# The fourth token group goes through sorted expert tiles, and results are scattered to token order

**Trace summary.** How to read it: one execution, slowest core, us unless ns; L and a number is a source line. 1 busy time by engine, 2 the same in 40 slices (tenths; PEclk the granted TensorE clock), 3 DMA queues, 4 the chain that set the end, 5 groups by cost and what they waited for, 6 DMA issues and landing times. The chain is left out here.

```text
span 377.3 us, 7112 instructions
## 1 busy us (share of the span) xinstructions
PE 343.3 (91%) x2105; PEld 197.9 (52%) x2106; DVE 241.5 (64%) x728; ACT 237.7 (63%) x424; POOL 166.8 (44%) x167
## 2 busy tenths in 40 slices
PE   8889999999999999998999899999899998811995
PEld 7566643444444454553553543579799963400441
DVE  0347548777737779888877764478989743403574
ACT  2576566777777667677676557367788875203561
POOL 5499997000007656268578376003332007771000
PEclk9999999999999999999999999699999999955899
DMA  7659911710056673345443011214342245310001
GB/s 222 184 145 412 400 37 58 192 31 2 0 131 172 158 149 71 84 114 171 111 133 68 2 42 52 63 42 119 97 127 80 59 131 144 85 49 21 30 28 56
DMA packets 47231, 40.27 MB, mean 107 GB/s; under 512 B 7010, under 2 KB 41426, under 8 KB 47066
## 3 DMA queue, kind: packets, MB, share of 16 engines
q1 hardware_dynamic: 44600, 35.99, 34.0%
q0 software_dynamic: 1568, 3.18, 2.9%
q10 hardware_dynamic: 1026, 0.65, 0.6%
HBM read 28.14 MB, written 11.67 MB: 105 GB/s over the span
## 5 line engine op out<-in xcount | busy, mean ns | idle before, releaser
L725 DVE SCALAR_TENSOR_TENSOR l<-bank,h 128x512 f16<-128x512 f32 x118 | 80.3, 683 | 21.5 <-ACT h L713 16.4
L701 ACT ACTIVATE bank<-bank,b1f 128x512 f32<-128x512 f32 x80 | 52.8, 660 | 63.4 <-PE bank L618 51.6
L667 PE MATMUL bank<-h,w 128*128 128x512 f32 x160 | 83.5, 604 | 0.0
L794 POOL TENSOR_TENSOR acc<-acc,tmp 128x512 f32<-128x512 f32 x32 | 43.0, 1342 | 70.0 <-DVE tmp L772 57.3
L701 ACT ACTIVATE h<-bank,b1f 128x512 f32<-128x512 f32 x80 | 55.0, 687 | 21.6 <-remote 10.5
L713 ACT ACTIVATE h<-bank 128x512 f16<-128x512 f32 x108 | 64.2, 595 | 3.7 <-PE bank L657 1.2
L616 PE MATMUL bank<-xh,whl 128*128 128x512 f16 x128 | 48.6, 379 | 1.2 <-DVE l L725 1.1
L618 PE MATMUL bank<-xh,whl 128*128 128x512 f16 x128 | 48.5, 379 | 0.0
L617 PE MATMUL bank<-xl,whl 128*128 128x512 f16 x128 | 48.5, 379 | 0.0
L772 DVE SCALAR_TENSOR_TENSOR tmp<-bank,b2T,Gs 128x512 f32<-128x512 f32 x28 | 20.9, 746 | 36.7 <-remote 20.5
L694 ACT ACTIVATE bank<-bank,b1f 128x256 f32<-128x256 f32 x76 | 30.9, 444 | 16.7 <-PE bank L595 14.7
(11 more groups left out here) (220 smaller groups left out, 662.3 us busy)
## 6 DMA issues: line engine op xcount, KB each, us to landing
Gs<-gates SPq DMA_DIRECT2D x40, 256.0 KB, 5.2
wraw<-in_w SPq DMA_DIRECT2D x16, 512.0 KB, 3.7
sorted_in<-zer SPq DMA_DIRECT2D x14, 448.0 KB, 6.3
wraw<-sorted_in SPq DMA_DIRECT2D x19, 128.0 KB, 2.2
sorted_out<-yo SPq DMA_DIRECT2D x19, 128.0 KB, 1.8
first<-in_xtm SPq DMA_DIRECT2D x1, 1024.0 KB, 8.9
mg<-in_gbc SPq DMA_DIRECT2D x8, 128.0 KB
w<-in_w SPq DMA_DIRECT2D x8, 128.0 KB, 2.3
```

The costliest lines, as they stand in the source:

```text
L667: pe.matmul(o[:, :], w2[:, e, j * 128:j * 128 + 128], h32[:, nfull[u] % NH, :], start=(c == 0), stop=(c == 3))\
L701: act.activation(o, bank[u % 4][:, :], ACT.Gelu if layer else ACT.Gelu_apprx_tanh, bias=b1f[layer][:, e * 4 + c:e * 4 + c + 1], scale=1.0 ...
L725: dve.scalar_tensor_tensor(l16[:, slot(u), :], bank[u % 4][:, :], HS, h16[:, slot(u), :], ALU.mult, ALU.subtract).then_inc(s_lo, 1)
L794: eng.tensor_tensor(a, a, tmp[:, i % NTMP, :], ALU.add).then_inc(s_acc, 1)
```

**Timings so far.**

| what | value |
|---|---|
| time, median of 3 runs | 374.22 us (374.13 to 379.57) |
| the profiled execution's own time | 379.17 us |
| its span, first to last instruction | 377.3 us |
| mean granted TensorE clock | 0.961 of full speed |
| busy: TensorE, VectorE, ScalarE, GpSimd | 343.3, 241.5, 237.7, 166.8 us |
| tiles of the first three groups | about 238 to 304 us |
| dense pass of group 4 | about 302 to 374 us |
| the 24 gathers on GpSimd | 311.6 to 341.5 us |

**Task.**

```python
xn = (x - mu) * rsqrt(var + eps) * gamma + beta
probs = softmax(xn @ gate_w)
w, idx = top_k(probs, 2); w = w / sum(w)
cw = sum(w[..., None] * one_hot(idx, 8), axis=2)
h = gelu(einsum('bld,edh->eblh', xn, w1) + b1)
out_e = einsum('eblh,ehd->ebld', h, w2) + b2
output = einsum('ble,ebld->bld', cw, out_e) + residual
```

**Modification.** Group 4 is now sorted as well, into a buffer of its own (`late_in`), and makes 15 tiles of 128 rows behind the 19 tiles of 256. The dense pass of layer 1, its gates and its second copy of the weights are gone. Every sorted row carries two more half-precision columns, which hold the number of its place in token order (twice the token, plus which of its two choices). When a tile is finished, GpSimd scatters its rows by this number into `sorted_out`, one indirect DMA for 128 rows, and no gathers are left: each group's results are read back with one plain DMA, weighed, transposed and added. The rows of a padding place carry a number of 1 << 20, and a minimum with a spare place of their own keeps them apart. `h32` (free once layer 0 is done) holds the results of eight tiles instead of three, four tile loads can be under way instead of three, and group 4's steps take the same positions as the middle groups'.

```diff
+NB = 512 * 2 // 128 + E - 1
+NBP = (NB + 1) // 2
+NTP = NTL + NBP
+RW = 2 * D + 2
...
-NY = 3
+NXR = 4
+NY = 8
...
-PLACE = [LATE, MID, MID, {"s1": 5.5, "s2": 7.5, "lg": 17.6, "d": 17.2, "top": 17.8, "e": 19.0, "w": 21.5}]
+LAST = dict(MID)
+LAST.update({"scatter": 3.4})
+PLACE = [LATE, MID, MID, LAST]
...
-    out += [(1, e, 3, None) for e in range(E)]
...
-SHARE, SHARE0, SHARE1 = 0.75, 1.0, 1.0
+SHARE, SHARE0, SHARE1 = 0.75, 1.0, 0.75
...
-    UNITS += [("dense", s, c) for s in range(NS0, NS0 + E) for c in range(4)]
+    UNITS += [("late", j, 0) for j in range(NB)]
...
-        WP = [MO + AT["weigh"] + 1.7 * i for i in range(TA)]
+        WP = [UD + 8.6 + 0.62 * i for i in range(TA)] + [NU + LAG + 4.0 + 0.1 * i for i in range(4)]
...
+                if kind == "late":
+                    q = (NTL + v // 2) % NX
+                    r = tile_number(pe, "pe", NTL + v)
+                    pe.wait_ge(t_xl, NTL + v // 2 + 1)
+                    bank_read(pe, u - 4)
+                    a = xt[:, q, (v % 2) * 128:(v % 2) * 128 + 128]
+                    b_ = xt[:, q, TS + (v % 2) * 128:TS + (v % 2) * 128 + 128]
+                    for k in range(4):
+                        w_h, w_l = expert_weights(r, k * 128), expert_weights(r, 1024 + k * 128)
+                        oo = o[:, k * 128:k * 128 + 128]
+                        pe.matmul(oo, w_h, a, start=True, stop=False)
+                        pe.matmul(oo, w_h, b_, start=False, stop=False)
+                        last = pe.matmul(oo, w_l, a, start=False, stop=True)
+                    last.then_inc(s_m1, 1)
+                    return
...
+                if kind == "late":
+                    r = tile_number(pe, "pe", NTL + v)
+                    for k in range(4):
+                        w_h, w_l = expert_weights(r, 512 + k * 128), expert_weights(r, 1536 + k * 128)
+                        a, b_ = h16[:, slot(u), k * 128:k * 128 + 128], l16[:, slot(u), k * 128:k * 128 + 128]
+                        pe.matmul(o[:, 0:D], a, w_h, start=(k == 0), stop=False)
+                        pe.matmul(o[:, 0:D], a, w_l, start=False, stop=False)
+                        last = pe.matmul(o[:, 0:D], b_, w_h, start=False, stop=(k == 3))
+                    last.then_inc(s_m2, 1)
+                    return
...
+                if kind == "late":
+                    for k in range(4):
+                        last = act.activation(bank[u % 4][:, k * 128:k * 128 + 128], bank[u % 4][:, k * 128:k * 128 + 128],
+                                              ACT.Gelu, bias=b1f[1][:, k:k + 4 * (E - 1) + 1][:, bass.ds(r, 1)],
                                               scale=1.0 / (WS * XS))
                     last.then_inc(s_g, 1)
                     return
...
-                pool.indirect_dma_start(scx, bass.IndirectOffsetOnAxis(idx[:, k, i:i + 1], 0), xs[:, i, :], None)\
+                pool.indirect_dma_start(scx if g < GA else scl, bass.IndirectOffsetOnAxis(idx[:, k, i:i + 1], 0),
+                                        xs[:, k, i % 4, :], None)\
                     .then_inc(t_sc, 16)
...
+                if i == NTL:
+                    sp.wait_ge(t_sc, 16 * 2 * NT)
+                if i >= NXR:
+                    sp.wait_ge(t_xl, i - NXR + 1)
...
             def evac_x(eng):
...
+                own = 8 * NG + ZC + 2 * i
+                eng.tensor_tensor(ixy[:, 2 * i:2 * i + 2].unsqueeze(2), xrd[:, i % NXR, :, :], dstc[:, own:own + 2].unsqueeze(2), ALU.min)
...
-            def sp_out(sp):
-                sp.wait_ge(t_yo, i + 1)
-                sp.dma_start(scy[i * TS:i * TS + TS, :].rearrange("(z p) d -> p z d", p=128),
-                             yo[:, i % NY, :].rearrange("p (z d) -> p z d", z=2)).then_inc(t_ys[i % NY], 16)
...
+        def to_tokens(i, z, ready):
+            def fn(pool):
+                pool.wait_ge(t_yo, ready)
+                pool.indirect_dma_start(scy, bass.IndirectOffsetOnAxis(ixy[:, 2 * i + z:2 * i + z + 1].bitcast(U32), 0),
+                                        yo[:, i % NY, z * D:z * D + D], None).then_inc(t_ys[i % NY], 16)
+            return fn
...
-        def gather(i, k):
-            n = 2 * i + k
...
-                pool.indirect_dma_start(yg[:, n, :], None, scy, bass.IndirectOffsetOnAxis(idx2[:, k, i:i + 1], 0))\
-                    .then_inc(t_yg[i], 16)
-            return fn
...
+        def collect(g):
+            def fn(sp):
+                if g == 0:
+                    sp.wait_ge(s_m2, US)
+                if g in (0, GA):
+                    returned(sp, NTL if g == 0 else NTP)
+                sp.dma_start(yg[:, 8 * g:8 * g + 8, :].rearrange("p (t k) d -> p t (k d)", t=4),
+                             scy[1024 * g:1024 * g + 1024, :].rearrange("(t p k) d -> p t (k d)", t=4, p=128)).then_inc(t_yg[g], 16)
+            return fn
+
+        for g in range(NG):
+            at("sp", UD + LAG + 3.0 + 0.1 * g if g < GA else NU + LAG + 2.0, collect(g))
```

More of the change, by code:

```diff
@@ L140, in unit0 @@
     def unit0(s):
-        return 4 * s if s < NS0 else UD + 4 * (s - NS0)
-    RES = [("dense", s) for s in range(NS0)] + [("tile", i) for i in range(NTL)] + [("dense", s) for s in range(NS0, NS0 + E)]
+        return 4 * s
+    RES = [("dense", s) for s in range(NS0)] + [("tile", i) for i in range(NTL)] + [("late", j) for j in range(NB)]
     res_of = {x: q for q, x in enumerate(RES)}
@@ L148, in last_unit @@
         kind, v = RES[q]
-        return unit0(v) + 3 if kind == "dense" else US + 2 * v + 1
+        return unit0(v) + 3 if kind == "dense" else US + 2 * v + 1 if kind == "tile" else UD + v
     with ExitStack() as ctx:
@@ L317, in build_adaln_ffn @@
         s_w16 = sem("s_w16")
-        s_w2b = [sem(f"s_w2b{e}") for e in range(E)]
-        s_w2f = sem("s_w2f")
         t_rk = sem("t_rk")
         t_ix = sem("t_ix")
-        t_pl = sem("t_pl")
+        t_tl = sem("t_tl")
+        t_zd = sem("t_zd")
         t_te = sem("t_te")
@@ L326, in build_adaln_ffn @@
         t_sc = sem("t_sc")
-        t_xr = [sem(f"t_xr{i}") for i in range(NX)]
+        t_xr = [sem(f"t_xr{i}") for i in range(NXR)]
         t_tr = sem("t_tr")
@@ L331, in build_adaln_ffn @@
         t_ys = [sem(f"t_ys{i}") for i in range(NY)]
-        t_yg = [sem(f"t_yg{i}") for i in range(TA)]
+        t_yg = [sem(f"t_yg{g}") for g in range(NG)]
         t_mo1 = sem("t_mo1")
@@ L341, in build_adaln_ffn @@
         s_scr1 = [sem(f"s_scr1_{g}") for g in range(NG)]
-        s_gtb = [sem(f"s_gtb{i}") for i in range(GA)]
+        s_gtb = [sem(f"s_gtb{i}") for i in range(NG)]
         s_out = sem("s_out")
@@ L430, in is_split @@
             kind, v, c = UNITS[u]
-            return kind == "tile" or c not in FULL[STEPS[v][0]]
+            return kind != "dense" or c not in FULL[0]
         SPLIT = [is_split(u) for u in range(NU)]
@@ L469, in build_adaln_ffn @@
         kept = sorted(range(ND), key=lambda s: (STEPS[s][2], s))
-        for s in range(NS0 + E):
+        for s in range(NS0):
             if s >= ND:
@@ L597, in fn @@
                     return
[L598 to L611, removed]
+                if kind == "late":
[13 more added lines that the diff above has]
+                    return
+                _, e, g, k = STEPS[v]
+                if c == 0:
+                    pe.wait_ge(s_w, k + 1)
+                    pe.wait_ge(p_x, 2 * g + 2)
+                a = xh[:, g // 2, (g % 2) * 512:(g % 2) * 512 + 512]
+                b_ = xl[:, g // 2, (g % 2) * 512:(g % 2) * 512 + 512]
+                w_h = wh[:, k, c * 128:c * 128 + 128]
+                w_l = wl[:, k, c * 128:c * 128 + 128]
                 if u >= 4:
@@ L686, in fn @@
             def fn(act):
-                if kind == "tile":
-                    r = tile_number(act, "act", v)
+                if kind != "dense":
+                    r = tile_number(act, "act", v if kind == "tile" else NTL + v)
                 act.wait_ge(s_m1, u + 1)
@@ L814, in add_b2 @@
             return fn
-        for g in range(GA):
+        for g in range(NG):
             at("dve", BP[g] + 0.02, add_b2(g))
@@ L826, in build_adaln_ffn @@
                 continue
-            if i + 1 in done0.values() or (kind == "y" and v >= NS0):
+            if i + 1 in done0.values():
                 at("dve", pos + 0.05, add(i, kind, v))
@@ L1023, in build_adaln_ffn @@
         at("act", -101, act_loads)
-        for name in ("bias", "gw1", "fgc", "iota8", "sort", "lang"):
+        for name in ("bias", "gw1", "fgc", "iota8", "sort", "lang", "dst"):
             load_sem(name)
@@ L1045, in fn, with pool_spare @@
                 if i == 0:
-                    sp.wait_ge(t_zm, 3)
-                sp.dma_start(zr[i, :, :], zer[:, :].bitcast(F16)).then_inc(t_z, 16)
-            return fn
+                    sp.wait_ge(t_zd, 1)
+                if i < NZ:
+                    sp.dma_start(zr[i, :, :], zer[:, :].bitcast(F16)).then_inc(t_z, 16)
+                    return
+                r0 = (i - NZ) * 128 * ZC
```

(109 more changed lines are left out.)

234 lines of the change are left out of this document (106 added, 128 removed).

**After the run.** Slower: a run takes 5.6% more time than it did.

| what | before | after |
|---|---|---|
| time, median of 10 runs beside each other | 377.63 us (374.13 to 379.57) | 398.42 us (395.77 to 400.49) |
| ratio to before | | 1.0557 [1.0511, 1.0602] |
| span of the profiled execution | 377.3 us | 399.1 us |
| granted TensorE clock | 0.961 | 0.933 |
| 256-row tiles, first to last result copy | 250.2 to 307.1 us (56.9) | 255.0 to 344.5 us (89.5) |

The kernel became 5.6% slower. Of the 21.8 us between the two spans, 4.8 come before the first tile's result, 32.6 in the stage of the 256-row tiles, and the end, counted to the end of the span, gives 15.6 back (70.2 us behind the last tile before, 54.6 after).

What follows compares the result with a forecast made beforehand. The prediction replaced the last dense stage by late tiles priced on ScalarE and VectorE plus an end chain: 302 + 3 tile stage + 30 late tiles + 10 chain + 3 store + 2 beyond the span = 350 us, 338 to 364 in 8 of 10.

Steps and rivals of the forecast that it cites:

- 302 us: First term of the sum: the time up to the old dense stage, which starts at 301.71 us on the chain.
- 72.7 us off for the dense stage: Kernel's last stage, group 4's dense pass from 301.71 to 374.4 us: the change removes it whole, gathers included.
- its hole from 331 to 349 us: Inside the dense stage: TensorE busy 2.66 of 18 us at half clock while 24 row gathers went out on GpSimd.
- 3 us for the tile stage: 256-row tile stage: added scatters and sorting on GpSimd nearly fit beside the tiles, VectorE has little left; 3 us more.
- 0.95 us each: GpSimd's time per scatter, some 0.95 us, for 38 plus 15 scatters, with 8 more for sorting.
- I take 30 us: Stretch of 15 late 128-row tiles, with the weighing of twelve earlier token tiles at 0.63 us each: 30 us.
- 1.3 to 2.2 us: Each late tile on ScalarE, four gelus and three copies in four: 1.3 to 2.2 us; VectorE 1.4 us.
- The end chain: Kernel's end: last scatter, landing, read-back, weighing, transposes and adding, about 10 us as an estimate.
- the rival: Every indirect GpSimd transfer starves the engines: 53 scatters cost about 45 us, time 395 us; slower overall given 0.06.
- slower: Outcome for the whole kernel, given 0.06, against 0.87 for faster by over 2% and 0.07 for within 2%.

**Why the forecast of a faster kernel was wrong.**

The change was forecast at 350 us (338 to 364); it measured 398.42, against 377.63 for the kernel before beside it.

**Main cause.** The change replaces 24 indexed transfers on GpSimd by 61 new ones, and indexed transfers that followed one another on GpSimd kept TensorE, VectorE and ScalarE from issuing: beside a row of eleven of them TensorE was busy 3.76 of 13 us, VectorE 1.68 and ScalarE 0.31. With all 61 (53 result scatters, and eight that sort group 4) made plain transfers from the same engine, the changed kernel took 375.62 us, 1.0043 of the kernel before: practically the whole net loss of 5.6% is theirs. With only the 53 made plain it took 383.48 us (1.024). So some 12 us belong to the 53 and some 7 to the eight, each to within about 4 us, working from the ratios with their intervals and a time of before of about 373 us. Extra indexed scatters in the old kernel, 38 of them writing to memory that nobody reads, made it 2.8% slower by themselves (1.028 [1.0191, 1.0369]). It is neither the queue nor the bytes: the plain stores went through the same queue, with the same 2752 packets and 5.63 MB, as the scatters. Nor is it that they stand close: 13 plain stores from GpSimd at 0.53 us each left TensorE busy 13.92 of 14 us. Whether it is the index itself, the scattered places that it names, or GpSimd's longer work on it isn't separated.

This is why the kernel got slower, but not all of why the forecast missed: without the 61 indexed transfers it still stood 26 us above 350. By the trace of that run, 5 us of these lie in where the tile stage ends: the forecast took 302 us, but in the kernel before the last tile's result came at 307.1; 3 are a later first tile (253.3 against 250.2 us); 7 are the tile stage, which took 10 us more and not 3; and 11 are the late tiles, which took 41 us from the last large tile and not 30.

**What the removed stage was worth: smaller than it looked.** The forecast took 72.7 us off for the dense stage and noted its hole from 331 to 349 us beside the 24 gathers. The cause of the hole it placed in the gathers, rightly: with plain loads in their place the old kernel took 356.13 us (0.9508), and the hole closed (TensorE busy 18.00 of 18 us). But that also says that from the last tile to the end of the span the old kernel needs 49.4 us without the hole, in place of 70.2. The new late tiles and end chain take 55.1 us (320.2 to 375.3) even with plain transfers in place of all 61. So the exchange of stages gains nothing by itself. Its one gain was to be rid of the hole, and it made holes of the same kind elsewhere.

**The step that failed first: "3 us for the tile stage".** The forecast allowed the 256-row tiles 3 us more for all that was added to them. It counted the scatters as time on GpSimd (0.95 us each, which held: 0.97) and asked whether GpSimd and VectorE had room. They had. The stage grew by 32.6 us (56.9 to 89.5) on TensorE's side. Of this 13.9 us went away with the 53 plain stores, and 8.7 more with the eight plain sorting stores. The last 10 us (66.9 against 56.9) have no run of their own. The trace of the run without indexed transfers shows 6.5 of them between the 4th and the 10th tile (27.4 us against 20.9), where group 4's conditioning and sorting steps now stand. In that stretch TensorE's longest wait is 1.89 us, of the transposes of group 4's rows for VectorE's copy of a tile's rows; that these steps cost the 10 us is argued, not isolated.

**The second: "I take 30 us" for the late tiles.** From the last large tile to the last late one took 40.5 us (344.5 to 385.0). The forecast priced a late tile by ScalarE and VectorE, 1.3 to 2.2 us, and TensorE at nothing. ScalarE's price held (a 128-column gelu took 343 ns; it was busy 17.09 of 40 us), but it doesn't set the pace. TensorE does for a good part: the 24 matmuls of a late tile use 16 weight addresses computed at run time, 0.124 us from one to the next, and with constant addresses in the kernel without the 61 indexed transfers the stage of 15 tiles fell from 39.8 to 31.8 us. The same weights are addressed as often for a 128-row tile as for a 256-row one, so halving the tile halves the work, not the address computations.

**What held.** The end chain, from the last late tile over its scatter and the read-back to the last addition, was put at about 10 us; it took 11 (385.0 to 396.3). The chain of waits of the changed kernel near its end (start, us, step):

```profile
384.32 0.96 POOL sorted_out L1941
...
385.60 2.22 DMA sorted_out<-h,ixy
...
387.95 4.40 DMA whl<-sorted_out
...
395.57 0.69 DVE acc L830
```

A scatter, its landing, and one read-back of 4.40 us make up most of it.

**The weight given to the rival.** The forecast named this mechanism, indirect transfers on GpSimd that starve the other engines, as the strongest way to a slower kernel, at 395 us, and gave "slower" a chance of 0.06. It had evidence for more: the only place in the old trace with two dozen indexed transfers in a row was also its only large hole, with TensorE, VectorE and ScalarE idle together. (Eight in a row, earlier in that trace, had done nothing.) That 395 us came near the measured 398.42 was luck: the rival's price, 20 us per 24 gathers or 45 us for the 53 scatters, was too high, as 38 scatters spread over the tile stage cost the old kernel 12 us and the 61 cost the new one about 19; the longer late tiles and tile stage made up for it.

**What to carry to other kernels.**

Before a stage with a hole is replaced, find what the hole is due to by making the suspected operation plain in the old kernel, even if its results are then of no use; here that showed 5% to be gained, and the replacement carried the cause along. Price an indexed transfer on GpSimd by what it does to the other engines while it runs, not by its 0.96 us on GpSimd: 0.3 us of the kernel's time each, for 38 added to the old tile stage. Whether it helps to space them out was not tried. When tiles are made smaller, count TensorE's instructions and computed addresses per tile, which shrink less than the rows or not at all: a 256-row tile has 36 matmuls with 16 computed weight addresses, a 128-row tile 24 with the same 16.

**What the runs showed of the hardware.**

- Indexed transfers at 1.26 us from one to the next slowed the issue of engines that have no dependency on them. After the change TensorE then executed 17 matmuls in 13 us, most of them released by "issue". With small tiles this was there after about four sorting scatters (296.1 to 300.5 us), while beside the 512-column matmuls of the kernel before eight sorting scatters in a row did nothing, and its 24 gathers, beside such matmuls too, all but stopped TensorE only after 14 of them (328.68 us), and then until 6 us after the last. That the size of the matmuls makes the difference isn't shown. The stretch with the eight, and TensorE's list at the gathers:

```profile
216.00:228.00 12.00, 12.00 (x49) 5.57 (x48) 7.05 (x26) 6.66 (x11) 9.68 (x10) 1.00 0.13 43
```

```profile
328.68 0.38 PE L680 MATMUL bank<-l,first 128*128 128x512 f16 x1
...
347.78 0.45 PE L1918 MATMUL bank<-ident,mo 128*128 128x128 f32 x1 [14.04 <-DVE mo L1908]
```

- It isn't bandwidth: the hole of after moved 58 GB/s at a DMA share of 0.20, while the other engines ran undisturbed at 134 GB/s and 0.45 from 291 to 305 us with plain transfers in place of the 61. Why the issue of the other engines slowed stays open.
- Plain and indexed transfers of GpSimd went through the same queue (software_dynamic, 2752 packets and 5.63 MB with the 53 of either kind), but the two kinds differed here in GpSimd's time (0.54 us plain, 0.97 indexed) and in what they did to the other engines.
- The changed kernel's two instruction queues moved 21 packets with 0.34 MB and 19 packets with 0.16 MB in the whole span. In the hole from 299 to 312 us only one packet of the second one moved, and none of the first, so whether these queues have a part in the hole isn't shown.
- TensorE's sequencer took 0.124 us from one computed weight address to the next in the late tiles of the changed kernel (median of 239 steps). With constant addresses a late tile took 2.27 us in place of 2.84.
- In the changed kernel's hole the granted clock fell to half: from 299 to 304.8 us TensorE was busy 1.49 of 5.80 us at a granted clock of 0.97, from 304.8 to 312 us it was 0.50, and from 312 to 316 us, with TensorE busy all 4.00 us again, 0.66 on average. The 256-column matmuls from 304.8 to 314 us took 0.37 to 0.42 us each, where they had taken 0.27 before, which adds to the price of such a hole.
